# Expert loads at the freeing of their buffer, the position-term read ahead of the near minima, and gathers and sums spread over other steps

**Profiler page.** One profiled execution on the slowest core, in us unless ns is written; L12 is line 12 of the kernel. 1 busy time (PEld: TensorE's weight loads), 2 busy tenths in 40 slices (PEclk: granted clock), 3 DMA queues, 4 the chain that ended last, 5 costly groups with the idle time before them and its releaser, 6 DMA issues.

```text
span 555.3 us, 16057 instructions; the slowest of 8 cores (545.8 to 555.3 us)
## 1 busy us (share of the span) xinstructions
PE 445.8 (80%) x5846; PEld 358.5 (65%) x5846; DVE 351.8 (63%) x1060; ACT 291.7 (53%) x705; POOL 281.9 (51%) x427
## 2 busy tenths in 40 slices
PE   0789846686889988679989997689899989888566
PEld 0458632364668776568888876577788877666454
DVE  3679665866756767437766666548466675767344
ACT  0122533554745756427755765437465776776433
POOL 9131058976535564345643654345353845588400
PEclk9976957567999999779999999879899999989868
DMA  7138945457862554685863647568735544556962
GB/s 215 68 102 305 191 110 200 172 194 211 256 174 77 136 170 129 191 261 154 250 183 91 163 137 216 175 192 229 231 113 142 134 124 139 163 147 95 77 80 77
DMA packets 82116, 89.91 MB, mean 162 GB/s; under 512 B 7672, under 2 KB 63477, under 8 KB 82040
## 3 DMA queue, kind: packets, MB, share of 16 engines
q1 hardware_dynamic: 80504, 85.74, 53.3%
q0 software_dynamic: 1536, 3.15, 5.4%
HBM read 53.93 MB, written 35.98 MB: 162 GB/s over the span
## 4 chain that ended last, share of the span: by engine, by line
PE 43%; DMA 16%; DVE 15%; issue 8%; SPq 8%; POOL 4%; ACT 4%; DVEq 1%; ACTq 0%; POOLq 0%
PE po L660 9%; SPq L361 5%; PE aux L705 5%; PE lg L604 5%; PE aux L697 5%; PE pk L574 4%; PE tpy L635 4%; DMA band<-eout,row_from 3%; PE tpx L620 3%; DMA prow<-prob 3%; DVE least L1331 2%; DVE lg L1335 2%; DMA band<-skew 2%; PE pk L559 2%; DMA xt<-in_x 2%
## 5 line engine op out<-in xcount | busy, mean ns | idle before, releaser
L1300 DVE TENSOR_REDUCE least<-lg 128x1 f32<-128x512 f32 x128 | 87.9, 687 | 43.8 <-PE lg L604 43.5
L941 ACT ACTIVATE probT<-tpx 128x512 f32<-128x512 f32 x128 | 77.3, 604 | 71.3 <-PE tpx L620 68.1
L1012 POOL TENSOR_TENSOR near_band<-band,consts 128x256 f32<-128x256 f32 x128 | 92.4, 737 | 28.9 <-DVE least L1335 23.2
L1331 DVE TENSOR_REDUCE least<-lg 128x1 f32<-128x256 f32 (+1 forms) x128 | 54.9, 429 | 77.0 <-PE lg L604 76.0
L953 ACT ACTIVATE prob<-lg,nmax 128x256 f32<-128x256 f32 x128 | 60.5, 473 | 45.0 <-DVE nmax L1339 37.1
L660 PE MATMUL po<-probT,vb 128*18 128x128 f32 x2048 | 73.2, 286 | 4.3 <-issue 4.1
L604 PE MATMUL lg<-ka,qa 96*128 96x128 bf16 (+5 forms) x288 | 70.4, 273 | 2.2 <-DVE qlin L1090 1.4
L604 PE MATMUL lg<-kb,qb 96*128 96x384 bf16 (+2 forms) x224 | 64.9, 307 | 8.0 <-DMA kb<-opnd_b 8.0
L635 PE MATMUL tpy<-consts,prob 128*128 128x128 f32 x256 | 54.8, 297 | 13.2 <-ACT probT L958 12.3
L660 PEld LDWEIGHTS po<-probT,vb 128*18 128x18 f32 x2048 | 53.1, 102 | 15.6 <-issue 11.3
L1038 POOL TENSOR_SCALAR mfull<-nmax 128x4 f32<-128x4 f32 x32 | 8.0, 248 | 91.1 <-DVE nmax L1339 91.0
(11 more groups left out here) (192 smaller groups left out, 936.8 us busy)
## 6 DMA issues: line engine op xcount, KB each, us to landing
prow<-prob SPq DMA_DIRECT2D x96, 128.0 KB, 4.6
band<-skew SPq DMA_DIRECT2D x16, 576.0 KB, 5.6
near<-prow SPq DMA_DIRECT2D x64, 128.0 KB, 4.3
wi<-in_wi SPq DMA_DIRECT2D x16, 512.0 KB, 6.0
xn<-in_wo SPq DMA_DIRECT2D x16, 512.0 KB, 6.5
skew<-qlin SPq DMA_DIRECT2D x14, 512.0 KB, 5.5
prow<-prob SPq DMA_DIRECT2D x32, 96.0 KB, 2.1
qb<-opnd_b SPq DMA_DIRECT2D x16, 96.0 KB
```

The costliest lines, as they stand in the source:

```text
L941: a.activation(places(NT // 2, NT), tpx[:], ACT.Exp, scale=-1.0).then_inc(tpx_read, 1)
L1012: p.tensor_tensor(near_band[:, n % NW], band[:, hd % NB, t * P:t * P + WIN], inside[:], ALU.mult).then_inc(unfolded, 1)
L1300: v.tensor_reduce(found[:, 0:1], bank(far_bank(n)), AX.X, ALU.min).then_inc(far_least, 1)
L1331: v.tensor_reduce(found[:, 1:2], yb[:, end:], AX.X, ALU.min)
```

**Starting point.**

| | before |
|---|---|
| median of 3 runs | 551.76 us (549.52 to 555.64) |
| profiled execution | 557.23 us |
| its span, slowest core | 555.3 us (cores 545.8 to 555.3) |
| mean granted TensorE clock, that core | 0.895 |
| TensorE matmul busy | 445.8 us (80%) |
| VectorE busy | 351.8 us (63%) |
| ScalarE busy | 291.7 us (53%) |
| GpSimd busy | 281.9 us (51%) |
| 110 to 400 us: TensorE busy | 246.5 of 290 us |
| 515 to 530 us: TensorE busy, DMA share | 9.28 of 15 us, 0.95 |

**Computes.**

```python
xn = layernorm(x)                       # 8 x 1024 x 256, float32
# attention with relative positions, 16 heads of 16
rel = clip(r[:, None] - r[None, :], -64, 64) + 64
logits = (q k^T + q Ek[rel] + k Eq[rel] + Eq[rel] Ek[rel]) / sqrt(hd)
attn = softmax(logits)
att = attn v + attn Ev[rel]
# mixture of experts: 8 experts, top 2, capacity 128 tokens per expert and group
dispatch, combine = routing(xn, w_router)
h = gelu(einsum("gech,ehf->gecf", einsum("gth,gtec->gech", xn, dispatch), wi))   # 256 -> 1024
moe = einsum("gech,gtec->gth", einsum("gecf,efh->gech", h, wo), combine)         # 1024 -> 256
out = x + att + moe
```

**Change tried.** Three things change. The expert weight halves, the token tile `xin` and the store of an expert's result are issued by SyncE two steps after the slice that frees them, instead of three steps ahead of (or behind) their slice. VectorE's `prefetch` of a step stands between its far minimum and its near minima, instead of behind the near minima. GpSimd issues two gathers a step (steps 111 to 118), with a semaphore for each of the two choices; VectorE adds one tile a step (steps 118 to 133) instead of four a step (129 to 132).

```diff
--- before.py
+++ after.py
@@ -84,10 +84,10 @@
 MOE_KINDS = (("up", 0, 0), ("down", -1, 0), ("up", 0, 1), ("down", -1, 1), ("xin", 1, 0))
 MOE_END = MOE_FROM + 2 * (len(MOE_KINDS) * E + 4)
 GATHER = MOE_END + 4
-SUMS = 4
-SUM = GATHER + TOPK * NT + 2
+GATHERS = 2
+SUM = GATHER + TOPK * NT // GATHERS - 1
 SPREAD = 12
-FOLD = SUM + TOPK * NT // SUMS
+FOLD = SUM + TOPK * NT
 LATE = 2
 ZERO_DMAS = GH + 5
 
@@ -300,7 +300,8 @@
         xin_done, xinT_ready, up_done, hx_ready, hw_ready, ht_ready, hid_ready, down_done, eres_ready, eout_out = (
             sem(n) for n in ("xin_done", "xinT_ready", "up_done", "hx_ready", "hw_ready", "ht_ready", "hid_ready",
                              "down_done", "eres_ready", "eout_out"))
-        gathered, sum_ready, y_ready, y_out = sem("gathered"), sem("sum_ready"), sem("y_ready"), sem("y_out")
+        gathered = [sem(f"gathered{n}") for n in range(TOPK)]
+        y_ready, y_out = sem("y_ready"), sem("y_out")
 
 
         units = [(wq, OP_Q, 0), (wk, OP_K, 0), (wq, OP_Q, 1), (wk, OP_K, 1)]
@@ -411,33 +412,42 @@
                         ge(sp, rq_done, NCH * (g - 1))
                         load_a(OP_Q if what == "q" else OP_K, g, j)
 
+                def load_wi(u):
+                    e, part = divmod(u, UP)
+                    sp.dma_start(wi[:, u % 2], i["wi"][e].rearrange("(h p) f -> p h f", p=P)[:, :, UW * part:UW * (part + 1)]).then_inc(wi_in[u % 2], 16)
+
+                def load_wo(u):
+                    e, part = divmod(u, 2)
+                    sp.dma_start(wo[:, u % 2], i["wo"][e].rearrange("(t p) d -> p t d", p=P)[:, :, P * part:P * (part + 1)]).then_inc(wo_in[u % 2], 16)
+
+                def load_xin(e):
+                    sp.dma_start(xin[:], ein[e * CAP:(e + 1) * CAP]).then_inc(xin_in, 16)
+
                 def moe_loads(n):
-                    ahead = moe_slice(n + 3)
-                    if ahead and ahead[0] == "up":
-                        k = UP * ahead[1] + ahead[2]
-                        ge(sp, up_done, k - 1)
-                        sp.dma_start(wi[:, k % 2], i["wi"][ahead[1]].rearrange("(h p) f -> p h f", p=P)[
-                            :, :, UW * ahead[2]:UW * (ahead[2] + 1)]).then_inc(wi_in[k % 2], 16)
-                    if ahead and ahead[0] == "xin":
-                        e = ahead[1]
-                        if e == 0:
-                            sp.wait_ge(scattered, 16 * TOPK * NT)
-                        ge(sp, xin_done, e)
-                        sp.dma_start(xin[:], ein[e * CAP:(e + 1) * CAP]).then_inc(xin_in, 16)
-                    ahead = moe_slice(n + 3)
-                    if ahead and ahead[0] == "down":
-                        k = 2 * ahead[1] + ahead[2]
-                        ge(sp, down_done, k - 1)
-                        sp.dma_start(wo[:, k % 2], i["wo"][ahead[1]].rearrange("(t p) d -> p t d", p=P)[
-                            :, :, P * ahead[2]:P * (ahead[2] + 1)]).then_inc(wo_in[k % 2], 16)
-                    behind = moe_slice(n - 3)
-                    if behind and behind[0] == "down" and behind[2] == 1:
-                        e = behind[1]
+
+                    if n == MOE_FROM - 3:
+                        for u in range(2):
+                            load_wi(u)
+                        sp.wait_ge(scattered, 16 * TOPK * NT)
+                        load_xin(0)
+                        for u in range(2):
+                            load_wo(u)
+                    what, e, j = moe_slice(n - 2) or (None, 0, 0)
+                    u = 2 * e + j
+                    if what == "up" and e + 1 < E:
+                        sp.wait_ge(up_done, u + 1)
+                        load_wi(u + 2)
+                    if what == "down" and j == 1:
                         sp.wait_ge(eres_ready, 2 * (e + 1))
                         sp.dma_start(eout[e * CAP:(e + 1) * CAP], eres[:]).then_inc(eout_out, 16)
                         if e == E - 1:
-
                             sp.dma_start(xn[:], i["x"].rearrange("(t p) d -> p t d", p=P)).then_inc(x_again, 16)
+                    if what == "down" and e + 1 < E:
+                        sp.wait_ge(down_done, u + 1)
+                        load_wo(u + 2)
+                    if what == "xin" and e + 1 < E:
+                        sp.wait_ge(xin_done, e + 1)
+                        load_xin(e + 1)
 
                 def step(n):
                     g, at = divmod(n, ST)
@@ -1062,16 +1072,16 @@
                         p.tensor_scalar(hw[:, k % 2], hw[:, k % 2], GELU_A, 1.0, ALU.mult, ALU.add)
                         pool.drain()
                         p.tensor_tensor(hw[:, k % 2], hw[:, k % 2], hx[:, k % 2], ALU.mult).then_inc(hw_ready, 1)
-                    if GATHER <= n < GATHER + TOPK * NT:
-
-                        k, t = divmod(n - GATHER, NT)
-                        if n == GATHER:
+                    for m in range(max(0, GATHERS * (n - GATHER)), min(TOPK * NT, GATHERS * (n - GATHER + 1))):
+
+                        k, t = divmod(m, NT)
+                        if m == 0:
                             pool.wait_ge(eout_out, 16 * E)
                             pool.wait_ge(unfolded, NT * SPREAD)
                             for j in range(GH):
                                 pool.wait_ge(skew_out[j], 16 * NG)
                         p.indirect_dma_start(spread[k][:, t], None, eout, bass.IndirectOffsetOnAxis(row_from[:, k, t:t + 1], 0),
-                                             bounds_check=E * CAP, oob_is_err=False).then_inc(gathered, 16)
+                                             bounds_check=E * CAP, oob_is_err=False).then_inc(gathered[k], 16)
 
             @block.vector
             def _(dve):
@@ -1322,6 +1332,8 @@
                         low_a(3)
                     if n % ST == 0 and 0 < n < STEPS:
                         prefetch(n // ST, ST - 1)
+                    if n % ST and n // ST + 1 < NG:
+                        prefetch(n // ST + 1, n % ST - 1)
                     if n < STEPS:
 
                         hd, t = divmod(n, NT)
@@ -1337,8 +1349,6 @@
                         ge(dve, parts_ready, n // QD - 1)
                         dve.wait_ge(band_added, n + 1)
                         v.tensor_reduce(nmax[:, n % NM:n % NM + 1], found[:, 0:4 if at else 3], AX.X, ALU.min).then_inc(max_ready, 1)
-                    if n % ST and n // ST + 1 < NG:
-                        prefetch(n // ST + 1, n % ST - 1)
                     what, e, j = moe_slice(n - 4) or (None, 0, 0)
                     if what == "up":
 
@@ -1349,14 +1359,13 @@
                                                ALU.add, ALU.mult).then_inc(hid_ready, 1)
                     if SUM <= n < FOLD:
 
-                        if n == SUM:
-                            dve.wait_ge(gathered, 16 * TOPK * NT)
+                        k, t = divmod(n - SUM, NT)
+                        if k == 0 and t == 0:
                             dve.wait_ge(x_again, 16)
-                        if (n - SUM) * SUMS == NT:
+                        if t == 0:
+                            dve.wait_ge(gathered[k], 16 * NT)
                             dve.drain()
-                        for m in range((n - SUM) * SUMS, (n - SUM + 1) * SUMS):
-                            k, t = divmod(m, NT)
-                            v.scalar_tensor_tensor(xn[:, t, :], spread[k][:, t], gate[:, k, t:t + 1], xn[:, t, :], ALU.mult, ALU.add)
+                        v.scalar_tensor_tensor(xn[:, t, :], spread[k][:, t], gate[:, k, t:t + 1], xn[:, t, :], ALU.mult, ALU.add)
                     if n == FOLD:
                         dve.drain()
                         mine = slice(0, HD * (H - LATE))
```

**Forecast.** The prediction took TensorE to set the pace in the pipelined steps, idle in three places that the change touches: 551.8 - 15 (expert loads) - 5 (position read) - 6 (end) = 526 us, range 512 to 545 us.

**Effect.** Slower: a run takes 0.58% more time than it did.

| | before | after |
|---|---|---|
| median | 552.95 us (549.17 to 558.25, 20 runs) | 555.99 us (553.37 to 560.97, 20 runs) |
| ratio | | 1.0058 (95% interval 1.0039 to 1.0078) |
| span, slowest core of the profiled execution | 555.3 us | 551.5 us |
| mean granted clock, that core | 0.895 | 0.883 |
| waits of TensorE ahead of the up and down products | 21.2 us, 9 waits | none |

The changed kernel is slower by 0.6%, though the waits of the earlier trace rows that were to go did go or shrink. The two profiled executions have the opposite order (551.5 and 555.3 us of span); single executions of either kernel spread by more than the difference, so the traces are read here stage by stage and the total is taken from the timed runs. In some executions the cores of one die run slower at a lower granted clock; medians here are over all executions, while ratios, intervals and means over cores leave those out.

A forecast was written before the change was run, and what follows sets the result against it.

The forecast's parts named there:

- Expert loads: TensorE's waits ahead of the up and down products, 21.2 us, read as late weights; earlier load issue to give 15 us back.
- The read order: TensorE's weight loads for the position terms wait 21.2 us for VectorE's read; reading ahead of the near minima gains 5 us.
- The end: Last gather's 5.5 us wait and the block of sums removed: 8 us, less 2 for gathers crowding other transfers.
- The rival of the prediction: VectorE waits at step 118 for late gathers, pipeline stands, loads' gain absorbed: about 559 us; slower by over 1%, chance 0.06.

**Why the prediction was wrong.**

The forecast was 526 us, faster by 4.6%; the kernel went from 552.95 to 555.99 us, slower by 0.6%. Two steps failed. The largest term, 15 us for the expert loads, counted a wait of the pacing engine as time to be had back, and gave nothing on the slowest core. And the gathers were charged only for their transfers, nothing for GpSimd's own time.

The main cause of the slowdown is the gathers' rate. With gathers and sums changed alone the kernel took 561.53 us beside 554.51 us (ratio 1.0105). GpSimd's list for four steps (four score products, the splitting of the row minima and a product behind it, and the gathers) takes 10.54 us with one gather a step and 15.94 us with two on the slowest core, and at one a step it was already full (busy 17.63 of 20 us, with 0.45 us of waiting for another engine from 480 to 511 us). It then delivers the parts of the row minima late, and TensorE stood 4.9 us twice for them on the slowest core, with a lower granted clock around it (0.83 instead of 0.91 and 1.00 in the two windows from 480 to 520 us). Steps 112 to 126 took 47.0 us instead of 36.4 us on that core, which used up the 11.0 us that the end gained; averaged over the eight cores the two stretches together took 75.2 us instead of 73.8 us. The kernel before with extra work on GpSimd in eight steps, some 28 us of it, and no denser transfers, showed the same wait, 27.2 us of it, and took 579.38 us. The changed kernel with one gather a step and two sums a step had no such wait and no loss either: ratio 1.0006, beside 1.0058 of the changed kernel; the intervals of the two overlap.

Point by point the prediction stood so:

- Expert loads, 15 us forecast. The reading was right that TensorE's nine waits were weights that came late: all 21.2 us are gone. The size was wrong. With the loads moved alone the ratio to the kernel before was 0.9997 (0.9951 to 1.0043); a core's mean span fell by 3.1 us, the slowest core's not at all. The prediction did say that other waits, the position loads among them, would take a rest of it; what was left was 3.1 us on the mean core and none on the slowest. Right behind the removed waits lay the chain of the position terms, store, load and addition of the skewed band, in SyncE's one list: VectorE's waits for the band rose from 4.1 to 18.4 us and those for the skew tile's store from 3.2 to 16.7 us in the changed kernel. With the loads moved alone the two kinds of wait together rose on every core, from 7.3 to 9.8 us to 19.7 to 28.5 us. That these waits took the rest is read from the traces; no run shortened that chain to prove it. At step 16 the five first loads also go out together, and the store of a window behind them took SyncE 3.52 us to issue; how much of the longer steps 16 to 32 is due to that wasn't separated.
- The read order, 5 us forecast. TensorE's wait for the read fell from 21.2 to 7.5 us with this alone, and the kernel's time didn't move: ratio 0.9974 (0.9933 to 1.0015). The waits weren't on the path; the idle time changed its place and its name.
- The end, 6 us forecast. VectorE's 5.5 us for the last gather and the block of sums are gone and the end is 11.0 us shorter, so this term was mis-sized on the favourable side. What failed is the price on the other side: 2 us were set for gathers that crowd other transfers, and nothing for GpSimd's own time, which by its list comes to some 10.8 us over the eight steps (twice the difference of 15.94 and 10.54 us). The rows to see it were at hand: an issue takes GpSimd 1.04 us, and it was already busy 17.63 of 20 us from 480 to 500 us.
- The rival of the prediction, VectorE held at step 118 by gathers that land late, with the loads' gain absorbed by other waits, came near in time (559 us), but only its second half happened: after the change VectorE has no wait for a gather at its sums.

The Trainium skill, page "DMA: Bandwidth & Descriptors", section "SWDGE vs HWDGE vs iDMA", says that for transfers issued from GpSimd a processor of that engine computes the descriptors in software. The trace agrees with its consequence: on the slowest core of the changed kernel each gather shows as 0.99 to 1.19 us of GpSimd's busy time, in line with its other work. By that sentence a transfer issued by GpSimd has two prices, and the prediction counted one.

Still open: why the slowest core gains nothing from the loads while the mean core gains 3.1 us. The same holds for the whole change, where a core's mean span is 547.5 us beside 547.9 us and only the slowest core got slower. With gathers and sums changed alone, the two stretches that they touch are 2.4 us longer in the trace, less than half of the measured loss of 1.05%; the rest isn't located. And what the denser gather transfers cost by themselves is not known (a store of a window landed after 16.21 us among them).

**What to carry to other kernels.**

Before an engine that is off the path gets more work, add up its list over a whole period of its work and set it against the pace of the steps: here 15.94 us for four steps against some 10.8 us (2.7 us a step), where one gather a step had left no room. The small product that the pacing engine needed from it, made once in four steps, stood at the end of the backlog. A transfer issued by GpSimd has to be counted in GpSimd's time as well as in the transfers' time. And a wait of the pacing engine isn't yet what its removal gives: look for the chain that arrives just behind it, and give the term only the distance between the two.

**What the runs showed of the hardware.**

With a drain between an indirect gather and an elementwise product, GpSimd stood 1.95 to 2.16 us between the two in six of eight steps and 5.32 and 2.89 us in the first two, beside 1.04 us for the gather's issue itself. Without a drain the pause between two gathers is 0.27 to 0.30 us. Where GpSimd's list is full, the time added to it comes back nearly one for one in the steps that it serves: some 28 us added in eight steps made steps 112 to 126 28.0 us longer, and the kernel 24.8 us slower.
